# Statistics and search steps at other LSTM steps of VectorE's order in a four-layer graph network

## What was changed

Nothing is computed that was not computed before, and nothing is left out. In VectorE's order the statistics move from entries 0 and 1 to entries 2 (stream 0) and 3 (stream 1), the shift from entry 3 to entry 5, two of the four comparisons one entry on, the joining of halves from the last entry behind stream 1's cell to entry 9 behind stream 0's; the 32 search steps of an iteration are spread over entries 2 to 9 instead of 0 to 10. `search_beside` holds a pair for each entry, one number per stream, first for even and then for odd iterations. ScalarE's normalising of the 8 graphs begins at entry 5 instead of 4.

```diff
--- before.py
+++ after.py
@@ -1295,9 +1295,8 @@
             A = nc.scalar.activation
 
 
-            normalised_beside = {(3, 0, 0): range(0, 1), (3, 1, 0): range(1, 2), (3, 2, 0): range(2, 3),
-                                 (4, 0, 0): range(3, 4), (4, 1, 0): range(4, 5), (4, 2, 0): range(5, 6),
-                                 (4, 3, 0): range(6, 8)}
+            normalised_beside = {(3, 1, 0): range(0, 1), (3, 2, 0): range(1, 2), (4, 0, 0): range(2, 3),
+                                 (4, 1, 0): range(3, 5), (4, 2, 0): range(5, 7), (4, 3, 0): range(7, 8)}
 
             def normalise(n, s, graphs=range(GROUP)):
                 norm.scale_and_shift(act, n, s, group_of(X, n, s), H[s], graphs)
@@ -1443,11 +1442,11 @@
 
 
             search_beside = (
-                dict(zip(lstm, ((0, 1), (1, 0), (1, 1), (3, 3), (1, 1), (2, 2), (3, 3), (1, 1), (1, 1), (2, 2), (1, 1)))),
-                dict(zip(lstm, ((0, 1), (1, 0), (2, 2), (4, 4), (1, 1), (3, 3), (3, 3), (1, 1), (1, 1), (0, 0), (0, 0)))),
+                dict(zip(lstm, ((0, 0), (0, 0), (1, 1), (3, 3), (1, 1), (2, 2), (2, 2), (1, 1), (3, 3), (3, 3), (0, 0)))),
+                dict(zip(lstm, ((0, 0), (0, 0), (1, 1), (4, 4), (1, 1), (2, 2), (2, 2), (2, 2), (4, 4), (0, 0), (0, 0)))),
             )
 
-            compare_beside = ({lstm[7]: 0}, {lstm[1]: 1, lstm[6]: 2, lstm[9]: 3})
+            compare_beside = ({lstm[7]: 0}, {lstm[2]: 1, lstm[7]: 2, lstm[9]: 3})
 
             def moments(n, s):
                 if n < ITERATIONS:
@@ -1480,13 +1479,13 @@
                             front(s, front_of(i, step))
                         cell_of(s, i, step)
                         search.advance(dve, r, search_beside[part][step][s])
-                        if step == lstm[s]:
+                        if step == lstm[2 + s]:
                             moments(i + 2, s)
-                        if step == lstm[3]:
+                        if step == lstm[5]:
                             shift(i + 2, s)
                         if s and step in compare_beside[part]:
                             search.compare(dve, r, compare_beside[part][step])
-                        if part and step == lstm[-1] and s:
+                        if part and step == lstm[9] and not s:
                             search.join_halves(dve, r)
                         state_of(s, i, step)
                 if part:
```

## The computation

```python
h = jnp.maximum(_layernorm(x, axis=-1), 0.0)
# layer 0
h = relu(einsum('ts,bsh->bth', adj, h @ Wg0 + bg0))
h = relu(einsum('ts,bsh->bth', adj, h @ Wg1 + bg1))
for p in range(1, 5):                       # window lengths
    nw = T // p
    wins = h[:, :nw * p, :].reshape(B * nw, p, H)
    last = lstm_last(Wih[p-1], Whh[p-1], bih[p-1], bhh[p-1], wins)   # p steps
    h = h.at[:, arange(nw) * p + (p - 1), :].set(last)
x = x + h
```

## The kernel as it stood

| | before |
|---|---|
| measured time, median of 3 | 2171.93 us (2171.27 to 2171.97) |
| profiled execution: its time, its span | 2169.31 us, 2167.6 us |
| busy over the span: TensorE, VectorE, ScalarE, GpSimd | 85%, 62%, 59%, 17% |
| layer 0's LSTM steps | about 470 to 1240 us of the span |
| TensorE busy in 570 to 670 us, 770 to 870 us | 92.72 us, 92.71 us |
| VectorE busy in the same two | 81.09 us, 80.24 us |
| mean granted clock of TensorE over the span | 0.967 |

### One profiled run, no edit

One profiled execution on the slowest core, in us unless ns is written; L12 is line 12 of the kernel. 1 busy time (PEld: TensorE's weight loads), 2 busy tenths in 40 slices (PEclk: granted clock), 3 DMA queues, 4 the chain that ended last, 5 costly groups with the idle time before them and its releaser, 6 DMA issues. The chain is left out here.

```text
span 2167.6 us, 28046 instructions
## 1 busy us (share of the span) xinstructions
PE 1852.9 (85%) x7903; PEld 1275.8 (59%) x7903; DVE 1345.1 (62%) x5400; ACT 1276.4 (59%) x3263; POOL 361.5 (17%) x934
## 2 busy tenths in 40 slices
PE   4777777499899998999999709889687999999999
PEld 3556566457474756566674506556335676676676
DVE  5888888767877887778778776666472122121121
ACT  4666666476666666675656417787664544444542
POOL 3444444310200111110001012122000000000000
PEclk9999999999999999999999959999798999999999
DMA  5000000000000000000000000010140000000000
GB/s 205 1 1 1 1 1 1 1 1 1 1 1 0 1 0 1 1 1 1 1 1 1 1 7 39 40 40 20 52 143 1 20 20 16 15 20 11 20 20 20
DMA packets 14201, 39.42 MB, mean 18 GB/s; under 512 B 2784, under 2 KB 5216, under 8 KB 13664
## 3 DMA queue, kind: packets, MB, share of 16 engines
q1 hardware_dynamic: 14048, 37.65, 4.8%
HBM read 20.86 MB, written 16.78 MB: 17 GB/s over the span
## 5 line engine op out<-in xcount | busy, mean ns | idle before, releaser
L1333 ACT ACTIVATE layer_gates<-layer_bank,layer_weights_gate_bias 128x256 f32<-128x256 f32 (+2 forms) x624 | 333.5, 560 | 165.6 <-PE layer_bank L1276 154.6
L1276 PE MATMUL layer_bank<-layer_state,layer_weights_w_hh 128*128 128x256 f32 (+2 forms) x768 | 272.4, 436 | 0.0
L2044 PE MATMUL layer_bank<-layer_mixed,layer_w 128*128 128x512 f32 x512 | 223.5, 592 | 0.0
L1017 ACT ACTIVATE layer_normed<-network_x,layer_norm_shift,layer_norm_scale 128x128 f32<-128x128 f32 x400 | 164.7, 481 | 86.8 <-DVE layer_norm_shift L1009 86.8
L1274 PE MATMUL layer_bank<-layer_nodes_by_two,layer_weights_w_ih 128*128 128x512 f32 x416 | 200.9, 604 | 17.0 <-DVE layer_nodes_by_two L1414 17.0
L1003 POOL TENSOR_TENSOR layer_norm_scale<-layer_norm_variance,constant_neg_half 128x8 f32<-128x8 f32 x50 | 88.1, 1762 | 621.8 <-DVE layer_norm_variance L998 621.8
L1276 PEld LDWEIGHTS layer_bank<-layer_state,layer_weights_w_hh 128*128 128x128 f32 x768 | 145.3, 189 | 67.3 <-issue 30.6
L2044 PEld LDWEIGHTS layer_bank<-layer_mixed,layer_w 128*128 128x128 f32 x512 | 95.5, 190 | 111.4 <-issue 111.4
L545 POOL TENSOR_SCALAR multisection_signs<-multisection_polynomials 128x1088 f32<-128x1088 f32 x16 | 62.7, 3920 | 575.9 <-DVE multisection_polynomials L600 575.9
L1274 PE MATMUL layer_bank<-layer_nodes_by_four,layer_weights_w_ih 128*128 128x256 f32 x480 | 143.4, 393 | 16.9 <-DVE layer_nodes_by_four L1437 16.2
L320 PE MATMUL reduction_ps_av_rows<-graph_lap,reflectors_columns 128*128 128x127 f32 (+62 forms) x252 | 87.0, 442 | 78.0 <-DVE reflectors_columns L384 78.0
(11 more groups left out here) (371 smaller groups left out, 3957.1 us busy)
## 6 DMA issues: line engine op xcount, KB each, us to landing
x_kept<-network_x SPq DMA_DIRECT2D x16, 512.0 KB, 2.6
network_x<-x_kept SPq DMA_DIRECT2D x16, 512.0 KB, 3.6
result<-network_x SPq DMA_DIRECT2D x32, 256.0 KB, 2.0
layer_weights_w_ih<-in_w_ihT SPq DMA_DIRECT2D x1, 1024.0 KB, 24.3
layer_weights_w_hh<-in_w_hhT SPq DMA_DIRECT2D x1, 1024.0 KB, 25.7
layer_w<-in_l_w SPq DMA_DIRECT2D x1, 512.0 KB, 4.0
layer_w<-in_l_w SPq DMA_DIRECT2D x1, 256.0 KB, 4.0
layer_weights_wg<-in_wg SPq DMA_DIRECT2D x2, 64.0 KB, 24.7
```

The costliest lines, as they stand in the source:

```text
L1017: ins = self.nc.scalar.activation(out[:, b, :], x[:, b, :], ACT.Relu, bias=self.shift[s][:, b:b + 1], scale=self.scale[s][:, b:b + 1])
L1276: mm = MM(out, w_hh[:, p - 1, q * P:(q + 1) * P], state[s][:, 0:columns_of(p)], start=False, stop=True)
L1333: activated[s].done(A(gate[s][:, q, 0:n], gate_bank(s, step, q)[:, 0:n], ACT.Tanh if q == 2 else ACT.Sigmoid, bias=bias[:, k:k + 1]), (i, ...
L2044: mm = MM(to[:], w2[:, k, m * P:(m + 1) * P], T2[s][:, k, :, :], start=(k == 0), stop=(k == 1))
```

## Timing with the edit

The kernel needs nearly the same time, 0.19% more.

The changed kernel takes 2175.87 us (median of 13 runs, 2171.51 to 2177.9) against 2171.62 us (13 runs, 2167.01 to 2172.98) for the kernel before. The ratio is 1.0019, with a 95% interval of [1.0011, 1.0027]: slower, by some 4 us, and 2175.87 us lies just outside the forecast range of 2147 to 2175.

What follows compares the result with a forecast made beforehand. The prediction took TensorE to bound layer 0, with short waits for states that VectorE writes late as the remainder. Waits closed of 40 us less 30 us opened gave 10 us faster: 2162 us, range 2147 to 2175.

Steps and rivals of the forecast that it cites:

- 40 us of waits closed: Layer 0: 15.4 us before length 2, about 5 of slow matmuls, 10 before length 4, 10 before the transposes back.
- 30 opened: Layer 0: new waits of 14 us before length 3 and 16 us at the steps of length 4.
- 15.4 before length 2: Before length 2: all 15.4 us of TensorE's wait gone, as the statistics leave the two steps of length 1.
- 10 before length 4: Before length 4: 10 of 16.2 us gone, from a 2.5 us comparison in four iterations and one search step less.
- 10 before the transposes back: Before the transposes back: 10 of 13.4 us gone, as the last search step and the joining are moved.
- the two tens: Waits closed before length 4 (10 of 16.2 us) and before the transposes back (10 of 13.4 us).
- The wait before length 3: Last step of length 2: second stream's statistics, 2.4 us less the shift's 0.17, delay length 3's state six times: 14 us.
- The search steps inside length 4: Length 4: search steps, a rescaling and a comparison open waits of 2, 1.5 and 0.5 us, four times each: 16 us.
- First step that failed: First step of length 2: the opened waits list none for the first stream's statistics.
- ScalarE's wait for the later shift is hidden: ScalarE, with the shift moved later: its wait for the shift is hidden, with no time booked.
- 5 us of slow matmuls: Behind the wait before length 2: six matmuls took 4.49 us against 2.84; about 5 us counted as gone.
- The prediction's case for slower: Length 3 waits near 3 us with slow matmuls, length 4's reach 3 us, half the old stay: about 2184 us; chance 0.17.

## Review

### Why the prediction was wrong

The prediction was 10 us faster, 2162 us: 40 us of waits closed, 30 opened. The change is 4 us slower (ratio 1.0019 [1.0011, 1.0027]). The forecast went wrong by what it left out or took as a gain, three terms told below, and not by the waits that it did size.

**The main cause of the loss.** The second stream's statistics were put ahead of the state that ends length 2, for which length 3's first gates wait. With that one placement changed, both streams' statistics at the first step of length 2, the kernel takes 2153.54 us, 0.9937 [0.9917, 0.9958] of the kernel before: some 18 us less than with the change as made. TensorE's waits before length 3 are 3.7 us before the change, 17.3 after it and 3.5 in that kernel. The prediction had booked this wait; without it, and the slow matmuls behind it, the rest of the change is a gain.

**The waits closed were sized right in sum.** The prediction booked 35 us of waits (15.4 before length 2, 10 before length 4, 10 before the transposes back), and the trace shows 38.5 (17.0, 7.9, 12.2 and 1.4 elsewhere). That the two tens missed by 2 us in opposite directions is luck: before length 4 the odd iterations closed 9.7 us, and the even ones, where a rescaling of the search now stands in the last step of length 3, opened 1.8. What the prediction did not see is that the two halves of the change close the same wait. With the search part moved alone the wait before length 2 falls from 17.0 to 2.8 us, with the statistics part alone to 4.1. In the odd iterations, which made 10.4 of the 17.0 us, statistics and a comparison stood in a row ahead of the awaited state, and the wait goes whole when either of the two leaves. So the search part alone (search steps, comparisons and joining) makes the kernel some 18 us faster (0.9919 [0.9896, 0.9943]), and the statistics part alone (statistics, shift and normalising) 0.34% slower (1.0034 [1.0023, 1.0046]). Had the halves been independent, the product would be 0.9953; the whole change measures 1.0019, which is 14 us more. In the prediction the statistics' move was paired with a gain that the search steps' move had nearly earned already; put on top of the search part, it closes only some 5 us (2.8 before length 2, 2.0 before the transposes) and opens 24 (7.9 for a state inside a length, 13.6 before length 3, 2.6 for gates that ScalarE had not read).

**The wait before length 3 was sized right: 14 us forecast, 13.6 measured.** This step held, with its reason: 2.4 us of statistics ahead of a state that TensorE already awaited in the odd iterations. The slow matmuls behind such waits belong to the third step below.

**The search steps inside length 4 were sized right: 16 us forecast, 17.5 measured** (0.8 to 18.3 us). They are a cost, but not the cause of the loss, since the kernel with only the search part moved has 20.3 us of waits for a state inside a length and is still some 18 us faster than before.

**First step that failed: nothing was booked for the first stream's statistics.** They were moved to the first step of length 2, ahead of that step's state, and the prediction put this at nothing without a reason. TensorE had the other stream's three gates and front products to do meanwhile, and they did not suffice: it waited 1.37 to 1.63 us in each of six iterations, 8.8 us. The statistics are not the only cause: the search's first step, with the preparation of its chunk (1.22 us for one operation of it), now stands ahead of them. With the statistics part alone these waits are 4.1 us, with the search part alone there are none in those iterations. With some smaller waits the term comes to 9.4 us (26.9 for states inside a length, less 17.5 inside length 4).

**Second step that failed: "ScalarE's wait for the later shift is hidden".** The shift is what ScalarE needs to normalise a graph. In odd iterations it stands behind the rescaling that ends a chunk. ScalarE waits 3.09 us for it, reads the gates late, and TensorE waits 1.20 us for a free bank, three times: 3.6 us, where 1.0 us of such waits stood before. ScalarE's row and TensorE's row:

```profile
610.60 0.49 ACT L1017 ACTIVATE layer_normed<-network_x,layer_norm_shift,layer_norm_scale 128x128 f32<-128x128 f32 x1 [3.09 <-DVE layer_norm_shift L1009]
```

```profile
611.58 0.85 PE L1274 MATMUL layer_bank<-layer_nodes_by_three,layer_weights_w_ih 128*128 128x336 f32 x2 [1.20 <-ACT layer_gates L1332]
```

With the shift put ahead of the search steps both waits are gone and layer 0 is 4.4 us shorter in the trace; the times (1.0013 [1.0001, 1.0024] of the kernel before, against 1.0019 [1.0011, 1.0027]) are too close to tell.

**Third step that failed: 5 us of slow matmuls were booked as regained.** Before the change the long wait stood ahead of length 2, and the six matmuls behind it took 4.49 us instead of 2.84. After it waits of up to 2.86 us stand ahead of length 3, and the six matmuls behind them took 3.54 us instead of 2.01 in one iteration. The slow stretches moved with the waits: TensorE's busy time over layer 0 is 734.26 us before and 734.58 after, so the gain is nil. Where the long waits before both lengths go, some of it comes: 726.04 us with both streams' statistics at the first step of length 2, 730.87 with the search part alone, one execution each.

**The sum in the end.** Waits closed 38.5, opened 26.9 + 13.6 + 2.6 = 43.1: +4.6 us, and layer 0 is 4.9 us longer in the trace. From the forecast's -10 us the way there is -3.5 for the waits closed, +1.1 for the two terms opened that were booked, +9.4 for the first stream's statistics, +2.6 for the shift and +5 for the slow matmuls. The prediction's case for slower had one of these, slow matmuls behind a wait near 3 us ahead of length 3, but wanted half of the old waits to stay as well, which did not come, and its 2184 us was too much.

### What to carry to other kernels

When a change moves two kinds of work away from one awaited result, take each move alone first: a wait that needs both is closed by either, and the second move has only its own new place to pay for. Work for later iterations may delay a result where the engine that awaits it has a long stretch of other work to do first. Here the second stream's statistics cost nothing at the first step of length 2, where TensorE had about 7 us of the other stream's gates to compute, and at the last step they left waits of 2.2 to 2.9 us, where the other stream offered three short gates and a front product. And look for who reads a moved result: the shift was not awaited by TensorE, but by ScalarE, which TensorE awaits.

### What the runs showed of the hardware

The same wait had different prices. At the first gates of length 3 of the changed kernel a wait of 2.20 us was followed by six matmuls in 2.02 us in one iteration (at 491.88) and in 3.31 us in another (at 892.46). The granted clock shows it. It was 1.00 in 491 to 496 us, behind the first of these waits. Behind the second, and behind a wait of 2.85 us (at 995.11), it was lower, in the first two rows; the third row is of the kernel with both streams' statistics at the first step of length 2:

```profile
892.00:897.00 5.00, 4.54 (x9) 2.60 (x10) 4.51 (x13) 3.35 (x8) 1.91 (x1) 0.66 0.00 0
994.00:1002.00 8.00, 6.89 (x17) 4.20 (x18) 6.37 (x18) 4.98 (x11) 2.16 (x1) 0.79 0.00 0
```

```profile
975.00:983.00 8.00, 7.55 (x25) 4.43 (x25) 6.62 (x17) 5.70 (x12) 0.00 (x0) 1.00 0.00 0
```

The first number after the five busy times is the granted clock. In the first two a part of the stretch ran at 1.2 GHz, after idle times of 2.20 and 2.85 us (0.66 and 0.79 on average); in the third, with the wait at 0.45 us, all of it ran at 2.4 (1.00). The Trainium skill, on the page "TensorE: Matmul & The Clock Gate" (Part 1), says that the throttled state is the default and that activity releases it; the trace agrees, with 0.66 and 0.79 behind the waits and 1.00 without them. Why one wait of 2.20 us was followed by slow matmuls and the other not, no run shows.

Also unexpected: in the rescaling three operations of VectorE of one shape and kind (scale, then maximum, 128x64) follow one another, and the middle one took 0.99 us in all 16 cases of the trace, the others 0.22 to 0.23:

```profile
607.64 0.23 DVE L622 SCALAR_TENSOR_TENSOR multisection_next_term<-multisection_polynomials 128x64 f32<-128x64 f32 x1
607.90 0.99 DVE L623 SCALAR_TENSOR_TENSOR multisection_next_term<-multisection_polynomials,multisection_next_term 128x64 f32<-128x64 f32 x1
608.93 0.23 DVE L624 SCALAR_TENSOR_TENSOR multisection_next_term<-multisection_polynomials,multisection_next_term 128x64 f32<-128x64 f32 x1
```

In the kernel's text the factor is 1.0 in the middle one and -1.0 in the others. Whether that is the reason was not tried.
